# Eight of sixteen attention blocks moved ahead of the experts, and a slot table filled by plain transfers

**Profiler page.** One profiled execution on the slowest core, in us unless ns is written; L12 is line 12 of the kernel. 1 busy time (PEld: TensorE's weight loads), 2 busy tenths in 40 slices (PEclk: granted clock), 3 DMA queues, 4 the chain that ended last, 5 costly groups with the idle time before them and its releaser, 6 DMA issues.

```text
span 441.5 us, 9180 instructions
## 1 busy us (share of the span) xinstructions
PE 377.1 (85%) x2525; PEld 307.7 (70%) x2526; DVE 273.7 (62%) x774; ACT 232.6 (53%) x752; POOL 212.7 (48%) x213
## 2 busy tenths in 40 slices
PE   5389868959999908999999999999999998999840
PEld 1223758958999906788888888888888875666630
DVE  5699899736788705444455444445545434479994
ACT  1466745836888714445544544454454434566650
POOL 5234427777676750323333333333333332489983
PEclk9689889997999966999999999999999999999995
DMA  8852022444456231534434444343344313982222
GB/s 261 254 166 73 24 73 85 147 132 142 143 169 192 98 103 53 174 117 122 128 120 119 125 125 119 121 126 122 119 122 128 115 54 119 373 319 95 97 73 95
DMA packets 40432, 58.98 MB, mean 134 GB/s; under 512 B 6294, under 2 KB 27926, under 8 KB 40408
## 3 DMA queue, kind: packets, MB, share of 16 engines
q1 hardware_dynamic: 31712, 38.53, 29.3%
q0 software_dynamic: 6848, 18.70, 11.7%
q10 hardware_dynamic: 1848, 1.47, 1.1%
HBM read 35.79 MB, written 22.89 MB: 133 GB/s over the span
## 4 chain that ended last, share of the span: by engine, by line
PE 53%; DVE 14%; issue 10%; POOL 10%; DMA 5%; ACT 4%; SPq 1%; DVEq 0%; POOLq 0%; ACTq 0%
PE bank L1111 15%; PE bank L1113 14%; PE bank L1112 14%; POOL xres L721 4%; POOL xres L714 3%; DMA xn<-x 3%; PE bank L1238 3%; PE bank L1254 3%; PE bank L1189 2%; DVE xn L790 2%; DVE xst L768 2%; DVE exT_l L932 2%; ACT gact L539 2%; POOL rstd L706 1%; DMA ex<-slot_x 1%
## 5 line engine op out<-in xcount | busy, mean ns | idle before, releaser
L695 POOL DMA_INDIRECT slot_y<-ey,dest x71 | 68.4, 964 | 138.7 <-ACT ey L555 110.3
L999 DVE TENSOR_TENSOR hid<-gact,bank 128x256 f32<-128x256 f32 x71 | 29.9, 421 | 77.9 <-ACT gact L539 77.9
L680 POOL DMA_INDIRECT slot_x<-xn,pos x64 | 63.4, 991 | 28.3 <-issue 12.2
L1111 PE MATMUL bank<-ew,exT_h 128*128 x142 | 63.5, 447 | 5.1 <-DVE exT_l L932 5.0
L539 ACT ACTIVATE gact<-bank 128x256 f32<-128x256 f32 x71 | 27.4, 386 | 65.0 <-PE bank L1113 65.0
L1113 PE MATMUL bank<-ew,exT_l 128*128 x142 | 56.6, 399 | 0.0
L1112 PE MATMUL bank<-ew,exT_h 128*128 x142 | 56.6, 399 | 0.0
L1111 PE MATMUL bank<-w_h,xT_h 128*128 128x256 f32 x192 | 55.1, 287 | 0.0
L1112 PE MATMUL bank<-w_l,xT_h 128*128 128x256 f32 x192 | 54.9, 286 | 0.0
L1113 PE MATMUL bank<-w_h,xT_l 128*128 128x256 f32 x192 | 54.9, 286 | 0.0
L1111 PE MATMUL bank<-ew,hidT_h 128*128 x142 | 45.6, 321 | 1.0 <-DVE hidT_l L1003 1.0
(11 more groups left out here) (193 smaller groups left out, 959.0 us busy)
## 6 DMA issues: line engine op xcount, KB each, us to landing
ex<-slot_x SPq DMA_DIRECT2D x71, 129.0 KB, 2.0
y_tok<-slot_y SPq DMA_DIRECT2D x8, 1024.0 KB, 13.6
ew_f<-experts SPq DMA_DIRECT2D x24, 256.0 KB
xres<-x SPq DMA_DIRECT2D x16, 256.0 KB, 2.8
out<-xres SPq DMA_DIRECT2D x16, 256.0 KB, 2.1
xn<-x SPq DMA_DIRECT2D x6, 512.0 KB, 12.3
slot_y<-ey,dest POOLq DMA_INDIRECT x71, 2.4
xn<-x SPq DMA_DIRECT2D x4, 256.0 KB, 3.7
```

Source lines behind the costliest of these rows:

```text
L680: pool.indirect_dma_start(slot_x, bass.IndirectOffsetOnAxis(ap=pos[:, k, t:t + 1], axis=0), xn[:, t, :], None).then_inc(s["scattered"], 16)
L695: pool.indirect_dma_start(slot_y, bass.IndirectOffsetOnAxis(ap=dest[:, m % 4:m % 4 + 1], axis=0), ey[:, m % 4, :], None).then_inc(y_out[m ...
L999: v.tensor_tensor(hid[:, m % 2, :], gact[:, m % 2, :], h_ps[m % 2][:, F:2 * F], ALU.mult).then_inc(s["hid_done"], 1)
L1111: mm(dst, a_h, b_h, start=first, stop=False)
```

**Old kernel.**

| | before |
|---|---|
| time, median of 3 (lowest, highest) | 444.43 us (443.57, 446.13) |
| the profiled execution: time, span | 443.32 us, 441.5 us |
| mean granted TensorE clock, share of full | 0.947 |
| TensorE busy | 377.1 us (85%) |
| VectorE busy | 273.7 us (62%) |
| ScalarE busy | 232.6 us (53%) |
| GpSimd busy | 212.7 us (48%) |
| chain that ended last: PE, DVE, issue, POOL, DMA | 53%, 14%, 10%, 10%, 5% |
| moved by DMA | 58.98 MB |

**Reference program.**

```python
def lif(x, v_th): return (x >= v_th)
Q = lif(layer_norm(query @ Wq.T + bq, gq, betaq), 1.0)      # K, V alike: all zeros and ones
attn = Dh - hamming(Q, K) + log_pe_bias(N, N)               # 16 heads of 16, no softmax
out = lif(attn * scale @ V, 0.5)
out = lif(layer_norm(out @ Wo.T + bo, go, betao), 1.0)

expert_idx = top_k(softmax(xt @ router_w.T), 2)             # 8 experts, 2 of them per token
h = xt @ up_proj[e];  hidden = silu(h[:256]) * h[256:];  out_e = hidden @ down_proj[e]
x = x + out + sum(gate * out_e)
```

**Modification.** Attention blocks 0 to 7 (`EARLY = 8`) run between the projections and the experts, the other eight after them as before. The far sum and the correction of kv move ahead with them, and a piece of the far map and the Toeplitz tables are loaded early. The result of an early block is kept in the room of its q tiles and added to the residual by GpSimd during the expert loop. After the experts the sums of expert outputs are spread over the remaining rounds at 5/2 blocks a round instead of 4/3. The pads go: ScalarE issues four plain DRAM to DRAM transfers (9.4 MB) that fill all of `slot_x` with marked rows before the first scatter, and VectorE no longer works out pad positions. The scatter is paced: 24 tiles during the projections, one for each 5/4 projected tiles, and eight among the early attention blocks.

```diff
-Y_ROWS = TOPK * B * N + 2 * PADS
+Y_ROWS = TOPK * B * N + SLOTS
-PAD_TILE = 3
+BLANKS, BLANK_AT = 4, 2
+EARLY = 8
-LATE = 11
-LEAD = 3
+LATE = 13
+LEAD, STRIDE, PACED = 3, 5, 24
+FIRST, TABLES_AT = 2, 17
+XRES_FROM = 12
...
-    n = [min(max(k - LAG, 0) * 4 // 3, NB) for k in (a, a + 1)]
+    n = [min(max(k - EARLY - LAG, 0) * 5 // 2, NB) for k in (a, a + 1)]
...
# SyncE
+                if n == TABLES_AT:
+                    sp.wait_ge(s["ranked"], 1)
+                    sp.dma_start(toep_s[:, :, :], toep).then_inc(s["toep_in"], 16)
+                    sp.wait_ge(s["first_sent"], 16 * TOPK * FIRST)
+                    sp.dma_start(far_e[:, :], far_map[:, 0:EARLY * P]).then_inc(s["toep_in"], 16)
...
-            sp.wait_ge(s["scattered"], 16 * TOPK * NT)
-            sp.wait_ge(s["pads_done"], 16 * PC)
+            sp.wait_ge(s["spk_done"], G3 * NT)
+            sp.wait_ge(s["kv_done"], NT)
+            sp.dma_start(far_s[:, :], far_map).then_inc(s["far_in"], 16)
+            sp.wait_ge(s["scattered"], 16 * TOPK * (NT - FIRST))
             sp.wait_ge(s["piece_l"], PIECES - POOL_PIECES)
             for j in range(8):
                 load_tile(j, j % 4)
...
# ScalarE, in the stage that turns x
+            def blank_slots():
+                act.wait_ge(x_in[-1], 16 * B)
+                for q in range(BLANKS):
+                    rows = slice(q * SLOTS // BLANKS, (q + 1) * SLOTS // BLANKS)
+                    act.dma_start(slot_x[rows, :].rearrange("(p r) d -> p (r d)", r=16),
+                                  blank_rows[rows, :].rearrange("(p r) d -> p (r d)", r=16)).then_inc(s["blanked"], 16)
...
# GpSimd
+            pool.wait_ge(s["blanked"], 16 * BLANKS)
             pool.wait_ge(s["placed"], 1)
...
+            for t in range(PACED):
+                pool.wait_ge(s["proj_done"], G3 * (t * STRIDE // 4 + LEAD))
+                scatter(t)
+            pool.wait_ge(s["proj_done"], G3 * NT)
+            scatter(PACED)
+            pool.wait_ge(s["far_built"], 1)
+            scatter(PACED + 1)
+            for a in range(EARLY + 2):
+                if PACED + 2 + a < NT:
+                    pool.wait_ge(s["s_done"], a + 1)
+                    scatter(PACED + 2 + a)
+                if a >= 2:
+                    out_rstd(a - 2)
...
+            with pool.Fori(0, EARLY) as i:
+                for u in range(4):
+                    send(i * 4 + (XRES_FROM + u), u)
+                both = xres[:, bass.ds(i * B, B), :]
+                g.tensor_tensor(both, both, qT[:, bass.ds(i * B, B), :], ALU.add).then_inc(s["spk_added"], 1)
...
# TensorE, after the projections
+            pe.wait_ge(s["toep_in"], 32)
+            attend_near(0)
+            far_sum(range(NB - 1))
+            attend_near(1)
+            pe.wait_ge(s["spk_done"], G3 * (NT - 2) + 4)
+            far_sum([NB - 1]).then_inc(s["far_built"], 1)
+            for t in (NT - 2, NT - 1):
+                turn_q(t, t)
+                sum_kv(t, t)
+            pe.wait_ge(s["far_set"], 1)
+            mm(half_ps[:, :], half_s[:, :], far_v[:, :], start=True, stop=True).then_inc(s["half_summed"], 1)
+            attend_rest(0)
+            attend_rest(1)
+            turn_o(0)
+            for a in range(2, EARLY):
+                attend_near(a)
+                attend_rest(a)
+                turn_o(a - 1)
+                project_out(a - 2)
+            pe.wait_ge(s["owned"], 1)
...
+            turn_o(EARLY - 1)
+            project_out(EARLY - 2)
+            turn_ex(0, 0, 1)
+            project_out(EARLY - 1)
+            turn_ex(1, 1, 1)
```

More of the change, by code:

```diff
@@ L59, in expert_blocks @@
 def expert_blocks(a):
-    n = [min(max(k - LAG, 0) * 4 // 3, NB) for k in (a, a + 1)]
+    n = [min(max(k - EARLY - LAG, 0) * 5 // 2, NB) for k in (a, a + 1)]
     return range(*n)
+ALL_ADDED = next(a for a in range(EARLY, 2 * NB) if NB - 1 in expert_blocks(a))
 def spiking_moe(nc, x, w_all, router, bias, gain, beta, scale, experts, ident, ident_b, toep, far_map, far_pick,
-                head_mask, before, route_const, pad_mark, out):
+                head_mask, before, route_const, blank_rows, out):
     with ExitStack() as ctx:
@@ L209, in spiking_moe @@
         exT_l = put("exT_l", [P, 2, KC, P], F32R)
+        far_s = put("far_s", [P, NB * P], BF16)
         toep_s = put("toep_s", [P, len(OFFSETS), P], BF16)
-        far_s = put("far_s", [P, NB * P], BF16)
         banks = [ctx.enter_context(nc.psum_tensor(f"bank{i}", [P, 512], F32)) for i in range(8)]
@@ L231, in spiking_moe @@
         y_ps = [part(6, 0), part(7, 0)]
-        s_ps = [banks[2], banks[3]]
-        o_ps = [part(u, 0).bitcast(BF16) for u in range(2)]
+        s_ps = [banks[1], banks[2]]
+        o_ps = [part(3 * u, 0).bitcast(BF16) for u in range(2)]
         w_ps = [banks[4], banks[5]]
@@ L360, in _ @@
                 load_tile(j, j % 4)
[L361 to L366, removed]
+            for a in range(EARLY):
+                sp.dma_start(xres[:, a * B:(a + 1) * B, :], x_pairs[:, a, :, :]).then_inc(s["xres_early"], 16)
+            with sp.Fori(0, NB - EARLY) as i:
+                sp.dma_start(xres[:, bass.ds(i * B + EARLY * B, B), :],
+                             x_pairs[:, bass.ds(i + EARLY, 1), :, :].rearrange("p a b d -> p (a b) d")).then_inc(s["xres_in"], 16)
+                for u in range(4):
+                    load_tile(i * 4 + (8 + u), u)
+            with sp.Fori(NB - EARLY, QUADS - 2) as i:
                 for u in range(4):
@@ L475, in _ @@
                     sum_biases()
+                if g == BLANK_AT:
+                    blank_slots()
                 if g == 6:
@@ L533, in _, with keep_oT, out_squares @@
             last_steps(project)
+            def keep_oT(a):
+                act.wait_ge(s["o_turned"], a + 1)
+                if a >= 2:
+                    act.wait_ge(s["out_proj"], B * (a - 1))
+                nc.scalar.activation(oT[:, a % 2, :, :].rearrange("p c k -> p (c k)"), o_ps[a % 2], ACT.Copy).then_inc(s["oT_set"], 1)
+            def out_squares(a):
+                if a >= 2:
+                    act.wait_ge(s["w_var"], a - 1)
+                if a == 0:
+                    act.wait_ge(s["ssq_done"], G3 * NT)
+                else:
+                    act.wait_ge(s["w_ssq"], B * a)
+                act.wait_ge(s["out_proj"], B * (a + 1))
+                for b in range(B):
+                    nc.scalar.activation(junk[:, b, :], w_ps[a % 2][:, b * D:(b + 1) * D], ACT.Square,
+                                         accum_out=ssq[:, a % 2, b:b + 1]).then_inc(s["w_ssq"], 1)
+            for t in (NT - 4, NT - 3):
+                keep_qT(t, t)
+            act.wait_ge(s["far_built"], 1)
+            nc.scalar.activation(far_v[:, :], far_ps[:, :], ACT.Copy).then_inc(s["far_set"], 1)
+            for t in (NT - 2, NT - 1):
+                keep_qT(t, t)
+            for a in range(EARLY + 1):
+                if a < EARLY:
+                    keep_oT(a)
+                if a >= 1:
+                    out_squares(a - 1)
             def gate_act(j, m):
@@ L614, in gate_experts @@
                     nc.scalar.activation(row, row, ACT.Copy, scale=gates[:, 1, a * B + b:a * B + b + 1]).then_inc(s["gated"], 1)
-            for a in range(NB + 1):
-                if a == LAG:
+            for a in range(EARLY, ALL_ADDED + 1):
+                if a == EARLY + LAG:
                     act.wait_ge(s["gates_set"], 1)
@@ L672, in _, with scatter, out_rstd @@
                 piece_lower(n, n)
+            pool.wait_ge(s["blanked"], 16 * BLANKS)
             pool.wait_ge(s["placed"], 1)
-            for t in range(NT):
-                if t + LEAD <= NT:
-                    pool.wait_ge(s["proj_done"], G3 * (t + LEAD))
+            def scatter(t):
                 for k in range(TOPK):
                     pool.indirect_dma_start(slot_x, bass.IndirectOffsetOnAxis(ap=pos[:, k, t:t + 1], axis=0),
[L681 to L688, removed]
+                                            xn[:, t, :], None).then_inc(s["first_sent" if t < FIRST else "scattered"], 16)
+            def out_rstd(a):
+                pool.wait_ge(s["w_var"], a + 1)
+                if a >= 2:
+                    pool.wait_ge(s["w_spk"], B * (a - 1))
+                g.tensor_tensor(rstd[:, a % 2, 0:B], veps[:, a % 2, 0:B], neg_half[:, 0:B], ALU.pow).then_inc(s["w_rstd"], 1)
+            for t in range(PACED):
[9 more added lines that the diff above has]
+                    scatter(PACED + 2 + a)
+                if a >= 2:
+                    out_rstd(a - 2)
             def send(j, m):
@@ L696, in send @@
                                         ey[:, m % 4, :], None).then_inc(y_out[m % 4], 16)
-            loop(pool, 4 * QUADS, 4, send, peel=4)
+            for j in range(XRES_FROM):
+                send(j, j)
+            pool.wait_ge(s["xres_early"], 16 * EARLY)
+            pool.wait_ge(s["w_spk"], B * EARLY)
+            with pool.Fori(0, EARLY) as i:
+                for u in range(4):
```

(182 more changed lines are left out.)

71 lines of the change are left out of this document (10 added, 61 removed).

**Forecast.** It took TensorE's hole before the experts as room for eight attention blocks: 16 us for the later start, less 26 in the tail, plus 1 for the fill, is -9, so 435 us, 8 in 10 between 425 and 446.

**Outcome.** Run time went up by 8.3%.

The changed kernel takes 482.01 us (median of 10 runs, 478.88 to 482.84) against 444.77 us for the kernel before (10 runs): ratio 1.0826, 95% interval 1.08 to 1.0851, so 37 us slower. The profiled execution spans 481.4 us, 39.9 more than before.

The account below looks back on a forecast made before the run.

Parts of the forecast that it names:

- the hole: TensorE's gap between 154.75 us and the supposed fifth expert tile at 191.90 us: some 26 us lost.
- the later start: Start of the experts: the fifth expert tile comes at some 208 us, 16 later than before.
- 26 in the tail: After the even rhythm of expert tiles: the tail of 81 us loses eight attention blocks and takes about 55.
- 1 for the fill: Filling the table by 9.4 MB of plain transfers while DMA engines were a quarter busy: 1 us allowed.
- The size of the middle: Before the fifth tile: about 10 us of spikes, far sum and kv repair, eight blocks of 3.6 to 4 us, refill.
- VectorE's sums at 19.9 us: In the tail: sixteen blocks' sums of the experts stay, 19.9 us on VectorE beside 21.1 us on GpSimd.
- the 55 forecast: Tail, from the end of the even rhythm: about 55 us instead of 81.
- The slower case: Blocks stretched to 5.5 us, start 6 us later, tail 60 us: about 450 us; slower overall had chance 0.16.

**Why the prediction was wrong.**

The main cause of the slowdown: eight attention blocks were put in TensorE's line ahead of the experts, where the hole that they fill was far shorter than they are. From the last projection to the first expert product were 13.3 us before (154.4 to 167.7 us) and are 43.8 after (166.5 to 210.3). Below, a gate is the SiLU on ScalarE that each of the 71 expert tiles has once; the loop runs from the first gate to the last, the tail from the last gate to the end. With the pads put back in place of the fill the kernel takes 469.4 us against 443.7 before: in its profiled execution the experts start 31.8 us later, the loop is 10.3 longer and the tail only 13.6 shorter. The plain fill is the second cause: 10.1 us alone in the kernel before, 12.6 on top of the split. The prediction's sum was 16 us for the later start, less 26 in the tail, plus 1 for the fill: -9 us.

**The hole was measured wrongly.** The prediction took the product at 191.90 us for that of the fifth expert tile and found 26 us lost in the middle. It was the ninth: from 191.90 to 352.70 us the rhythm of four tiles, 10.7 us, repeats 15 times, which is 60 tiles, and three of the 71 follow, as the chain of waits of before and its gates from 352.7 us on show:

```profile
352.70 0.50 PE bank L1111
L539 ACT ACTIVATE gact<-bank x3: 384/385/386, 354.4 to 359.3; 128x256 f32<-128x256 f32 x3
```

From 154.75 to 191.90 us are 37.2 us; less eight tiles (21.4 us), 15.8 were lost, 10.7 fewer than believed. A fifth tile at 208 us, which the prediction called 16 later, makes the ninth one 27 later (218.7 against 191.90 us) by its own terms.

**The size of the middle was right.** The fifth tile at 208 us is a first one at about 197, some 43 us after the projections. Measured: about 44 (166.5 to 210.29 us), at one block in 3.6 us with TensorE's granted clock at 0.98 of full from 182 us on. That the attention blocks and not the scatter hold the start is shown: with the scatter done 15 us sooner the first gate stood at 212.9 us, as against 213.0; with four blocks in place of eight at that pace it came 17.0 us earlier, 15.6 of them in this stretch.

**The fill was put at 1 us, for the DMA engines were a quarter busy.** They were, without the fill (22% from 30 to 62 us). The fill takes them for 30 us: from 37 to 62 us they were 94% busy, and no compute engine was busy for even 7 of the 25 us. ScalarE stands in order behind a 256 KB weight piece that lands after 25.1 us, and with it the turning of x, the routing and the projections; with the pads put back, such a piece lands after a median of 2.5 us there. Some 20 us late in the routing, the kernel wins back about 8 by the end of the projections, which come 12 us later. Some 4 of the 8 are a wait of ScalarE: in the kernel before it stood still for 6.5 us from 89.83 us on, until the last pad, issued at 93.5 us, was through, and after the change it waits for 2.2 us there. The average share of the DMA engines said nothing of who waits behind 9.4 MB.

**The tail was to give 26 us and gave 12.** The prediction added up VectorE's sums at 19.9 us and kept them so. With half of the attention gone from between them, 22 of the 32 run beside a GpSimd add for over half of their time (10 before), at 1.18 us on average against 0.47 for those with none, and all take 28.6 us; VectorE is busy for 36.41 of the 37 us from 438. With GpSimd's last adds cut to one column they took 16.2 us and the tail came to 53.9 us. That this is near the 55 forecast says nothing for the forecast, as that kernel leaves most of the sum of the experts out. Removing TensorE's work from a stretch that three engines shared left the other two.

**The expert loop was not in the sum at all.** It is 9.5 us longer. Eight residual loads were issued ahead of a slot tile's load, and from the first to the ninth gate are 27.9 us, where the even rhythm makes 21.4. With the loads one by one inside the loop these were 21.3 us, the loop took 6.6 us less, and the kernel 471.8 us. The rest shows as pauses of some 0.55 us on TensorE ahead of eight groups of four tiles, in the chain of waits of after for one like this:

```profile
282.57 0.55 issue
283.13 0.50 PE bank L1132
```

Each comes some 3 us after the start of one of GpSimd's eight adds in the loop; with four blocks ahead of the experts there were four adds and four pauses. Their cause is open.

Put right and counted up to the ninth tile, as the prediction did, the sum is -9 + 11 (the hole) + 11 (the fill) + 1 (the middle) + 11 (the loop: 6.5 in its first eight tiles, 4.6 in the pauses) + 14 (the tail) = 39 us, against 39.9 between the two profiled executions and 37.2 between the medians. The slower case that the prediction named, 450 us, had GpSimd's scatters, the clock and the extra transfers as its causes, with blocks of 5.5 us and a start 6 us later. The blocks took 3.6 us, the clock was 0.98 of full in the middle from 182 us, and the scatter was not what held it; the extra transfers did cost, but 12 us by the end of the projections.

**What to carry to other kernels.**

Before work is moved into a hole, count the hole in the units of the loop behind it, and compare its length with the work's; what exceeds it delays everything behind, in full. What the old place gives back is read from the engine that remains there, not from the one that is relieved: here a block cost 3.9 us at the start and returned 2.3 in the tail. Before a bulk transfer is counted as hidden, look for engines that wait in order for a small one issued beside it, as ScalarE did here for 25.1 us. Loads for later belong behind the loads that the next step needs.

**What the runs showed of the hardware.**

**A small transfer beside a bulk one.** The DMA view of after from 25 to 65 us has, by queue, packets, MB and share of time, and by issue KB and median us to landing:

```profile
q10 hardware_dynamic: 256, 9.38, 70.5%
q1 hardware_dynamic: 935, 2.04, 15.4%
...
slot_x<-blank_rows ACTq DMA_DIRECT2D x4, 2289.8 KB, 20.0
ew_f<-experts SPq DMA_DIRECT2D x4, 256.0 KB, 13.9
```

The fill's packets hold 36.6 KB on average (9.38 MB / 256), those of the other queue 2.2 KB. Different queues did not keep the weight pieces from waiting: median 13.9 us, where the whole run has 2.9 and the kernel with the pads in place of the fill has 2.5 in the same stretch. The Trainium skill, "DMA: Bandwidth & Descriptors", section "Queues, rings and completion order", says that each DMA engine takes turns between its queues a packet at a time. The waits agree with that if the packets that the profile counts are those that take turns; no run here shows this, and none changed the packets' size.

**VectorE beside GpSimd.** VectorE's weighted sum of two SBUF operands took 957 ns on average in the tail: 1.18 us where a GpSimd add of 512 columns ran beside it for over half of its time, 0.47 us where none did. With GpSimd's last adds cut to one column the average was 573 ns. The compare of a PSUM operand in the same stretch took 474 ns on average, and 0.47 to 0.48 us with or without an add beside it. The Trainium skill, "SBUF — State Buffer", section "Who interferes with whom", says that a VectorE instruction with two SBUF inputs contends with a GpSimd instruction that reads SBUF, and one with at most one such input (outside certain modes) does not. The traces agree in both.
